# A convolution and window-attention kernel: where TensorE's loop over the attention tiles begins and ends

### Which function is being tuned?

```python
def _L0_conv_ref(x, weight):          # 3x3 convolution, padding 1, 256 -> 256 channels
    patches = jax.lax.conv_general_dilated_patches(x, (3, 3), (1, 1), ((1, 1), (1, 1)))
    return einsum('of,bfp->bop', weight, patches)

def _L1_conv_ref(x, qkv_w, proj_w, ...):      # linear attention in windows of 4x4 positions
    qkv = jnp.einsum('nchw,oc->nohw', windows(x), qkv_w)
    msq = jnp.concatenate([qkv, avg_pool5(qkv)], axis=1)      # 64 heads of 3 x 8 channels
    q, k, v = relu(msq[..., :8]), relu(msq[..., 8:16]), pad_with_one(msq[..., 16:])
    kv = jnp.einsum('ngld,nglm->ngdm', k, v)
    out = jnp.einsum('ngld,ngdm->nglm', q, kv)
    out = out[..., :-1] / (out[..., -1:] + 1e-15)
    y = jnp.einsum('nchw,oc->nohw', windows_back(out), proj_w)
    return batch_norm(y)

x = x + _L0_conv_ref(_gn(x), L0_conv_weight)
x = x + _L1_conv_ref(_gn(x), L1_conv_qkv_w, L1_conv_proj_w, ...)
```

### What was edited?

`tile` is cut in two, `small_arrays` (up to and with `keys_times_values`) and `whole_array` (the rest), whose bodies are unchanged. A turn of the loop now holds the whole-array work of a tile and then the small arrays of the tile after it. The small arrays of tile 1 come before the loop and those of tile 21 in its last turn. The order of the matmuls is the same as before; the loop's borders lie elsewhere in it. The places of `at_slot` are other ones: ahead of the whole-array work of tile 1 (the loop) and of tile 21; none is left ahead of tile 22 or of the last image's tile 0; a new one stands in the lead-in of the last image.

```diff
-SLOT_LEAD, SLOT_FIRST, SLOT_LOOP, SLOT_OUT = 152, 80, 92, (80, 56)
+SLOT_LEAD, SLOT_LOOP, SLOT_OUT, SLOT_LAST = 144, 236, 255, 171
...
-            def tile(T, e, s=None, v=None):
+            def small_arrays(T, e, s=None):
...
+            def whole_array(T, e, s=None, v=None):
...
                 if b + 1 < B:
                     pe.wait_ge(conv_added, 2 * v + 3)
-                else:
-                    at_slot(SLOT_FIRST)
-                for s in range(FIRST_LOOPED):
-                    tile(t0 + s, s % 2, s, v)
+                first = FIRST_LOOPED + LOOPED
+                small_arrays(t0, 0, 0)
+                whole_array(t0, 0, 0, v)
+                small_arrays(t0 + 1, 1, 1)
                 at_slot(SLOT_LOOP)
                 with pe.Fori(0, LOOPED // 2) as i:
                     for e in range(2):
-                        tile(t0 + i * 2 + (FIRST_LOOPED + e), (FIRST_LOOPED + e) % 2)
-                for s in range(FIRST_LOOPED + LOOPED, TILES):
-                    if s - FIRST_LOOPED - LOOPED < len(SLOT_OUT):
-                        at_slot(SLOT_OUT[s - FIRST_LOOPED - LOOPED])
-                    tile(t0 + s, s % 2, s, v)
+                        t = FIRST_LOOPED + e
+                        whole_array(t0 + i * 2 + t, t % 2)
+                        small_arrays(t0 + i * 2 + t + 1, (t + 1) % 2)
+                for s in range(first, TILES):
+                    if s == first:
+                        at_slot(SLOT_OUT)
+                    whole_array(t0 + s, s % 2, s, v)
+                    if s + 1 < TILES:
+                        small_arrays(t0 + s + 1, (s + 1) % 2, s + 1)
...
                     second_tile(b)
+                    at_slot(SLOT_LAST)
                     keep_warm(WARM_TILE)
```

More of the change, by code:

```diff
@@ L446, in units @@
                     return 2 if s is None else tile_units(s + d)
-                n0, n1, n2, n3, n4 = [held(pe, T + d) for d in range(5)]
-                masks, own_mask = held(pe, T * 2 + 2), held(pe, T * 2 + 3)
+                n0, n1, n2 = [held(pe, T + d) for d in range(3)]
+                masks = held(pe, T * 2 + 2)
                 pe.wait_ge(w_loaded, DMA)
@@ L467, in tile, with is_tile, units @@
                     keys_times_values(1, 1 - e, units(1))
+            def whole_array(T, e, s=None, v=None):
+                def is_tile(d):
+                    return s is None or 0 <= s + d < TILES
+                def units(d):
+                    return 2 if s is None else tile_units(s + d)
+                n0, n1, n2, n3, n4 = [held(pe, T + d) for d in range(5)]
+                own_mask = held(pe, T * 2 + 3)
                 half = None if v is None else {0: (v - 1, 1), TILES - 3: (v, 0), TILES - 2: (v, 1),
```

### What did one profiled run look like?

How to read it: one execution, slowest core, us unless ns; L and a number is a source line. 1 busy time by engine, 2 the same in 40 slices (tenths; PEclk the granted TensorE clock), 3 DMA queues, 4 the chain that set the end, 5 groups by cost and what they waited for, 6 DMA issues and landing times.

```text
span 2417.3 us, 112385 instructions
## 1 busy us (share of the span) xinstructions
PE 2366.7 (98%) x49576; PEld 2150.9 (89%) x49576; DVE 1730.8 (72%) x3206; ACT 1451.0 (60%) x3754; POOL 1170.9 (48%) x2365
## 2 busy tenths in 40 slices
PE   7999999999999999999999999999999999998998
PEld 7998899888998889988899888998889988897887
DVE  9887658767587765877658766687766876665764
ACT  2158861588516884178832788327882288813886
POOL 0037750477405773057730677216771167712776
PEclk9999999999999999999999999999999999999999
DMA  4000010000200001000010000100001000000000
GB/s 171 1 2 16 19 65 10 2 19 16 75 1 6 15 20 71 1 6 19 16 71 1 7 18 16 71 1 9 16 20 66 1 9 19 21 9 2 16 16 25
DMA packets 39114, 58.37 MB, mean 24 GB/s; under 512 B 4704, under 2 KB 36064, under 8 KB 36832
## 3 DMA queue, kind: packets, MB, share of 16 engines
q1 hardware_dynamic: 38880, 55.27, 6.4%
HBM read 29.57 MB, written 25.69 MB: 23 GB/s over the span
## 4 chain that ended last, share of the span: by engine, by line
PE 95%; DVE 2%; issue 1%; DMA 0%; ACT 0%; SPq 0%; POOL 0%; POOLq 0%; DVEq 0%
PE ps L354 33%; PE ps L425 15%; PE ps L373 12%; PE ps L414 10%; PE ps L400 9%; PE ps L380 9%; PE ps L389 4%; PE ps L434 3%; DVE dp L883 1%; DMA xs<-w_conv 0%; PE ps L336 0%; DVE xs L896 0%; DVE kv_part L989 0%; PE ps L365 0%; DVE rcp L999 0%
## 5 line engine op out<-in xcount | busy, mean ns | idle before, releaser
L354 PE MATMUL ps<-dp,wc 128*128 128x392 f32 x4608 | 840.8, 341 | 0.2 <-DVE dp L883 0.2
L354 PEld LDWEIGHTS ps<-dp,wc 128*128 128x128 f32 x4608 | 815.3, 188 | 5.3 <-issue 3.1
L1204 POOL TENSOR_TENSOR ve<-vpraw,vmask 128x1024 f32<-128x1024 f32 x200 | 381.0, 1905 | 349.8 <-ACT vpraw L665 349.8
L425 PEld LDWEIGHTS ps<-at,wp 128*128 128x128 f32 x3200 | 373.1, 191 | 47.5 <-DVE kvm L1016 46.4
L425 PE MATMUL ps<-at,wp 128*128 128x128 f32 (+1 forms) x3200 | 404.7, 280 | 1.0 <-ACT yb L700 1.0
L1175 POOL TENSOR_TENSOR qm<-qraw 128x64 f32<-128x64 f32 x200 | 59.5, 298 | 700.5 <-ACT qraw L672 699.9
L636 ACT CAST dp<-dt 128x896 fp32r<-128x896 f32 x128 | 121.0, 945 | 449.0 <-PE ps L354 356.3
L373 PE MATMUL ps<-wkv,xt 128*128 128x512 f32 x1200 | 324.8, 406 | 1.6 <-issue 1.6
L654 ACT ACTIVATE ve<-ps,vmask 128x256 f32<-128x256 f32 x800 | 314.3, 491 | 0.0
L414 PEld LDWEIGHTS ps<-kvm,qs 64*32 64x32 f32 x25088 | 233.5, 105 | 90.8 <-issue 88.8
L1016 DVE TENSOR_TENSOR kvm<-ps,hm 128x576 f32<-128x576 f32 (+1 forms) x400 | 277.4, 734 | 2.9 <-PE ps L400 2.8
(11 more groups left out here) (86 smaller groups left out, 3110.3 us busy)
## 6 DMA issues: line engine op xcount, KB each, us to landing
out<-xs SPq DMA_DIRECT2D x224, 112.0 KB, 1.8
xs<-x SPq DMA_DIRECT2D x14, 1344.0 KB, 7.5
xs<-x SPq DMA_DIRECT2D x14, 224.0 KB, 2.7
xs<-w_conv SPq DMA_DIRECT2D x2, 1152.0 KB, 12.2
xs<-x SPq DMA_DIRECT2D x2, 896.0 KB, 6.6
xs<-x SPq DMA_DIRECT2D x2, 672.0 KB, 7.8
kvm<-w_kv SPq DMA_DIRECT2D x1, 512.0 KB, 13.7
wp<-w_proj SPq DMA_DIRECT2D x4, 128.0 KB, 9.9
```

Source lines behind the costliest of these rows:

```text
L354: last = nc.tensor.matmul(ps[:, conv_bank(v, mt), 0:CONV_N], wc[:, part_w, k, kt * TAPS + dy, mt * P:(mt + 1) * P], dp[:, kk % 2, part_d, ...
L425: last = nc.tensor.matmul(ps[:, BANK_A + mt, Y0:Y0 + n], wp[:, q, mt * P:(mt + 1) * P], at[:, q, e, 0:n], start=(q == 0), stop=(q == QUADS ...
L1204: nc.gpsimd.tensor_tensor(ve[:, t % 2, :, 1].rearrange("p e (n m) -> p e n m", m=DIM + 1)[:, :, :, 0:DIM], vpraw[:].rearrange("p (n m) -> ...
```

### How long did it take before?

| | |
|---|---|
| time, median of 3 runs | 2421.53 us (2421.18 to 2421.76) |
| the profiled execution's own time, its span | 2419.14 us, 2417.3 us |
| granted TensorE clock, mean | 0.999 |
| TensorE matmuls busy | 2366.7 us (98%), 49576 instructions |
| VectorE, ScalarE, GpSimd busy | 1730.8, 1451.0, 1170.9 us |
| chain that ended last | TensorE 95%, VectorE 2%, issue 1% |
| DMA queue q8, kind instruction | 144 packets, 2.36 MB |
| DMA queue q14, kind instruction | 90 packets, 0.74 MB |

### What did the forecast say?

The prediction took TensorE to bound the kernel, with matmuls in 98% of the span. About half of the entry's 24.5 us, 12 us, less a little for new waits, gave some 11.5 us saved and 2410 us, between 2396 and 2427 us.

### Did it help?

New time over old: 1.0065, so slower.

The changed kernel takes 2437.45 us (median of 6 runs, 2436.28 to 2440.38), the kernel before 2421.66 us on the same chip (6 runs). The ratio is 1.0065, with a 95% interval of 1.0052 to 1.0078: some 15.8 us slower. The profiled execution has a span of 2435.4 us, 18.1 us more than before, at a granted clock of 1.0.

A forecast was written before the change was run, and what follows sets the result against it.

The forecast's parts named there:

- TensorE bounds the kernel, its matmuls and their order stay, and what moves is its waiting for code: Whole kernel: matmuls fill 98% of the span and stay unchanged; only the time TensorE waits for its code can move.
- some ten times as fast: Within a tile on TensorE: apparently the pace of small matmuls against the others; the prediction's own wording is not given.
- the steady turns stay at 7.57 us per tile: Later turns of an image's loop: already without a break in the small matmuls, so each tile keeps its 7.57 us.
- queued whole-array matmuls cover the late code at the entry: Loop entry: the turned loop is entered ahead of whole-array work, whose queued matmuls cover a late code fetch.
- half of the 24.5 us that the prediction puts on the entry comes back: First two tiles of each image's loop: entry costs 3.06 us, 24.5 us in 8 images; about 12 us is saved.
- VectorE's wait, some 0.7 us per image, as an echo of the breaks: TensorE's wait behind VectorE, once per image, 5.5 us in all: taken for an echo of the small matmuls' breaks.
- The way to a slower kernel that the prediction named: Loop entry: both breaks stay, whole-array work adds one of 1.11 us per image, 8.9 us more, 2430.4 us; slower: chance 0.19.

### Why was the prediction wrong?

The prediction was a faster kernel, 2410 us between 2396 and 2427 us; the kernel takes 2437.45 us. The main cause is two new waits of TensorE at the loop's new border. Ahead of `q_of_tile` every later turn waits 0.17 us for its taken branch, which makes tiles 4 to 20 cost 9.6 us more in 8 images. At the entry, code that comes late holds tile 1 (the first tile of an image's loop) up for about 1.5 us more per image, and tiles 1 to 3 cost 19.0 us more. The exit gives back 8.7 us.

**Right: TensorE bounds the kernel, its matmuls and their order stay, and what moves is its waiting for code.** TensorE's waits put down to "issue" rose from 19.1 to 43.1 us, summed over its list of waits, while those behind VectorE's `kv_part` hardly moved, 5.3 us after and 5.5 before. Of the 43.1 us, 14.9 stand ahead of `q_of_tile`, where most of it is the loop's branch and not late code. The prediction's "some ten times as fast" is in the trace too: in the turn of the control above, the 192 small matmuls of a tile take 2.30 us (1107.49 to 1109.79), 12 ns each, and its other 36 the 5.26 us that are left of 7.56, 146 ns each; every matmul has two records, 49576 weight loads for 49576 matmuls over the span.

**Wrong: the steady turns stay at 7.57 us per tile.** This step failed because the turns before had no idle at the branch, and I took that for a branch that costs nothing. It was covered. In the kernel before, a turn ended in whole-array work, `project` (L425) and the 6 matmuls of `keys_values` (L373), which take 1.6 us. Its trace shows the end of a turn; the last two lines are those of the branch (PEldq is TensorE's sequencer; durations in ns, shortest, median, longest), first in that stretch and then over the span:

```profile
1085.66 2.04 PE L425 MATMUL ps<-at,wp 128*128 128x128 f32 x16
1087.45 1.62 PE L373 MATMUL ps<-wkv,xt 128*128 128x512 f32 x6
1089.00 1.30 PE L414 MATMUL ps<-kvm,qs 64*32 64x36 f32 x128
...
L526 PEldq COMPARE_BRANCH  x1: 218/218/218, 1086.7 to 1086.7; - x1
...
L526 PEldq COMPARE_BRANCH  x80: 76/208/241, 184.6 to 2382.6; - x80
```

The sequencer took the branch at 1086.7 us, when TensorE was still in `project` and had `keys_values` before it, so that the branch was over long before the next tile. In the changed kernel the branch itself is as long:

```profile
L537 PEldq COMPARE_BRANCH  x80: 76/208/233, 190.0 to 2406.0; - x80
```

But now a turn ends in 64 short matmuls (L400). In the turn that starts at 1102.34 us the branch comes at 1101.8, those matmuls end at 1102.11, and TensorE runs dry: the tile behind the branch takes 7.71 us, the other tile of the turn 7.56. With the border moved one group on, so that the 8 matmuls of `q_of_tile` (about 1 us) stand ahead of the branch, tiles 4 to 20 went from 1037.84 back to 1027.85 us and the kernel from 1.0065 to 1.0028 of the time before. With the head of the loop at another place of its fetch block, 20 instead of 236, the idle stayed, 1.5 us in 8 turns. So where the branch lands, at place 20 or 236, made no difference, and the work ahead of it did. Moving the border also changed the group that follows the branch, from `q_of_tile` to `turn`; but the branch there is again covered, and not shorter: one starts at 1096.3 us and lasts 0.22 us, and the matmuls of `q_of_tile` ahead of it run from 1096.42 to 1097.58.

The record of this branch lasts 0.21 to 0.24 us the 72 times that it is taken and 0.08 us the 8 times that it is not, before and after the change.

**Wrong: queued whole-array matmuls cover the late code at the entry, and half of the 24.5 us that the prediction puts on the entry comes back.** Instead of 12 us less, tiles 1 to 3 cost 19.0 us more. (The 24.5 us was one image's cost times 8; over all 8 images tiles 1 and 2 took 142.5 us, 21.5 more than 16 tiles of 7.56.) In the fourth image the break of 1.11 us in tile 1 became two, of 1.20 and 1.25 us, the second ahead of `turn`, the whole-array group behind `q_of_tile`. What came after the loop's border was not the question; how much work the code ahead of it held was.

TensorE's code comes in pieces of one size (fetch blocks, by the name in the kernel): the 144 packets of q8 carry 2.36 MB, 16.4 KB each, and in the straight code from 927.06 to 1029.27 us eight of them start for 2027 records of TensorE, 253 for each. The jumps of `at_slot` to a place in such a piece stand in the trace as the branches of its line, L339. After the break at 1066.38 us TensorE has 174 records, of 22 and 64 short matmuls and two semaphores, and then the jump to place 236 (1067.37); behind it come 20 records, the last of them the first weight load of `turn`, and then the break of 1.25 us. So, by my estimate from these counts, the piece was entered at 1066.38, some 60 of its places were jumped over, and it ends 20 places behind place 236. It was used up in 2.7 us, from 1066.38 us to the end of `q_of_tile` at 1069.09, and the next packet had come only at 1067.6. Queued matmuls covered little of it: TensorE's last record ahead of the break is at 1068.82 and its matmuls end 0.27 us later, where it is 0.20 us ahead of the break in the small matmuls (1064.98 to 1065.18): in both, missing code stops the engine at once.

Places alone moved the break: giving tile 1's small arrays their old place cut it from 1.25 to 0.38 us, and the loop's head at place 20 made it 2.77 us. With the head at place 20 the sequencer stands in the jump to the loop's head itself. These are all the jumps to such places, three per image, first in the changed kernel and then with the head at place 20; the longest lasts 0.33 us in the one and 3.16 us in the other:

```profile
L339 PEldq COMPARE_BRANCH  x24: 169/173/325, 148.6 to 2406.1; - x24
...
L339 PEldq COMPARE_BRANCH  x24: 169/300/3156, 148.6 to 2421.1; - x24
```

With nothing jumped over ahead of the loop (and tile 1's small arrays placed to suit) the break ahead of `turn` vanished in all 8 images. That kernel has the turned loop with the border behind `q_of_tile` and takes 0.9974 of the time before (0.9964 to 0.9983); its tiles 1 to 3 take 1.1 us more than before the change, its tiles 4 to 20 the same, and its exit 9.4 us less. So the turning itself costs next to nothing; the branch behind short matmuls and the places did.

I take q8 for the queue that brings TensorE's code, and its packets for the moments at which the code comes: it has one packet for 253 of TensorE's records in straight code, none while the loop's later turns repeat (1086.9 to 1225.5 us), and the breaks end behind its packets. The trace of the changed kernel from 1060 to 1064 us, in 40 slices of 0.1 us:

```profile
GB/s 0 0 0 0 0 0 0 0 0 0 0 0 0 0 0 0 0 0 0 0 0 0 0 0 0 0 0 0 0 0 0 0 0 0 0 0 0 164 0 0
...
q8 instruction: 1, 0.02, 1.8%
```

One packet, at 1063.7 us, and the break in tile 1's small matmuls ends at 1066.38. Later packets are at 1067.6, 1073.5 and 1082.8 us, and breaks end at 1070.35, 1076.13 and 1085.48: each 2.6 to 2.75 us behind its packet; behind two more, at 1077.4 and 1086.9, there is no such break. Before the change it is the same, 1055.1 and 1063.5 us ahead of 1057.67 and 1066.18. Over all 8 images of the changed kernel the 28 breaks of more than 0.25 us in tiles 1 to 3 end 2.2 to 2.9 us behind the last packet. What sets the moment of the packet was not tried.

**Wrong in the reading: VectorE's wait, some 0.7 us per image, as an echo of the breaks.** With nothing jumped over ahead of the loop, the fourth image has no break put down to "issue" of more than 0.12 us in tiles 1 and 2, and the wait for `kv_part` in tile 2 is still there, with 0.91 us. The other way round, the last image has a break of 0.90 us in tile 1 before the change, and of 0.87 to 3.11 us in the other kernels, and in none of them is there such a wait in its tile 2. It belongs to the first seven images, in which the next image's convolution follows, for a reason that stays open. So the 5.1 us of it in tile 2 before the change were no echo of late code; the rest of the 5.5 us on the list, 0.4 us, does not stand at the entry.

**The way to a slower kernel that the prediction named** had one of the two costs: both old breaks stay and a new one of 1.11 us comes per image, for 2430.4 us. That is what the entry did (the new break is 9.9 us in 8 images, where 8.9 were named); the cost per turn was not in it, and the prediction gave a slower kernel a chance of 0.19.

**Not foreseen: the exit.** Tiles 21 and 22 take 132.94 us instead of 141.66, with the places ahead of them changed. Before, their small matmuls broke off for 5.6 us in 8 images; after, they do not, and 1.5 us stand ahead of `q_of_tile` instead. The gain was there in every experiment (132.2 to 133.2 us), and all of them kept those places or moved them along with the border. It was not varied by itself, so what made it is not shown.

### What carries over to other kernels?

Put a loop's border where the engine has long work queued ahead of the branch (here 8 matmuls of about 1 us in all covered a branch of 0.22 us, and 64 short ones left 0.17 us of idle); a branch that costs nothing in the profile may only be covered, so look at what stands ahead of it before moving it. Ahead of an entry, count how much work each piece of code holds: with places jumped over and short instructions a piece was used up here in 2.7 us, and the breaks ended 2.6 to 2.75 us behind the packet, and a shift of a few dozen places moved this kernel by more than the edit that it came with (the loop's head at place 20, in one run: 2452.41 us, 1.0144 of the kernel before on its chip, where place 236 has 1.0065). Several such places in one change are judged stretch by stretch, since a gain of 8.7 us at the exit hid nearly a third of the loss of 28.6 us here.

### What did the runs show of the hardware that was not expected?

Code that had been run once in the loop brought no packet again. In the changed kernel, between 1100 and 1160 us, the list of DMA queues has no q8, the queue whose packets stand 2.2 to 2.9 us ahead of the ends of TensorE's breaks:

```profile
q1 hardware_dynamic: 1440, 1.15, 5.6%
q14 instruction: 3, 0.02, 0.2%
```

A turn has 929 records of TensorE from branch to branch (two for each of its 456 matmuls, and 17 others), which by the 253 for each packet is between three and four pieces of code, and its branch brings no packet, only 0.17 us of idle: from tile 5 to tile 18 q8 moves nothing in any of the 8 images.

A break at a border of two pieces of code was 0.38, 1.25 or 2.77 us by nothing but the place of the code, at the same entry in the fourth image.

The loop's branch had the same length whether it cost time or not: 0.21 us in the median before and after the change, with no idle of TensorE before and 0.17 us per turn after.
